# Attention groups written as one sequence of 100 TensorE steps, with bank rings that run on over groups

## The edit

The order of a group's 100 steps is one string (`s` score head, `m` maxima unit, `t` turn, `v` value unit). TensorE, ScalarE and GpSimd all go through it. The banks of `m` and `t` are counted over the whole run of groups, and so are the three banks of `s`. The `v` steps no longer stand after every fourth `s` throughout. The first maxima of a group's run (16 of the next group) and the places of the first turns are written as constants.

```diff
-    LEAD = 3
-    SHARES = (0.3, 0.18, 0.18, 0.18, 0.16)
...
-    PERIOD = -(-len(ITEMS) // M_BANKS) * M_BANKS
...
-    S_PERIOD = -(-SU * QPK // S_BANKS) * S_BANKS
...
+    ORDER = ("mmsssmvsmmsmsmmsvmsmsmmsmsmvsmmss"
+             "mmsmvtmssmsmmmsvsmsmmsmmssvsmsmsm"
+             "smsmsvsmmssmmvtmmsmssmvmmssmmsvmsm")
+    FIRST_MAXIMA = 16
+    FIRST_TURNS = (26, 11)
...
+    RING = first_steps + [step for g in range(GROUPS) for step in steps(g) if step[0] in "mt"]
+    BANK = {step: i % M_BANKS for i, step in enumerate(RING)}
+    BANK_USER = dict(zip(RING[M_BANKS:], RING))
...
-            before = s_user(u * QPK + h)
-            if not (g == 0 and before < 0):
-                pe.wait_ge(exp_done, n * QPK + before - u * QPK + 1)
+            if n >= S_BANKS:
+                pe.wait_ge(exp_done, n - S_BANKS + 1)
...
         def group(g):
...
+            for kind, n in steps(g):
+                if kind == "s":
+                    s_head(n)
+                elif kind == "m":
+                    maximum_scores(pe, n)
+                elif kind == "t":
+                    turn_shift(pe, n)
+                else:
+                    u = n % SU
+                    value_unit(g, u)
...
         for g in range(GROUPS):
-            group(g)
+            for kind, n in steps(g):
+                if kind == "s":
+                    exponentials(n)
+                    if ended:
+                        take_sums(*ended.pop())
+                elif kind == "t":
+                    take_shift(n)
+                elif kind == "v" and n % SU in CHUNK_LAST:
+                    ended.append((g, CHUNK_LAST.index(n % SU)))
...
+        def group(g):
+            for kind, n in steps(g):
+                if kind == "s":
+                    mask_behind(n)
+                elif kind == "m" and n % MU == MU_HALF + 1:
+                    split_maxima(n // MU, 0)
+                elif kind == "m" and n % MU == MU - 1:
+                    split_maxima(n // MU, 1)
+                elif kind == "v" and n % SU == STAGE_AT and g < LAST:
+                    pool.wait_ge(pv_done, g * SU + len(probs))
+                    stage_values(g + 1)
```

More of the change, by code:

```diff
@@ L1269, in attention_programs @@
-    FIRST_ITEMS = sum(len(slot) for u in order[:LEAD] for slot in PLACES[u])
-    PERIOD = -(-len(ITEMS) // M_BANKS) * M_BANKS
-    TURN_AT = [turn_first, SU - LEAD + 1]
-    assert AHEAD * QPK <= ITEMS.index(("turn", 1)) < FIRST_ITEMS
-    assert turn_first < SU - LEAD and ITEMS.index(("turn", 1)) < ITEMS.index(("turn", 0))
-    S_PERIOD = -(-SU * QPK // S_BANKS) * S_BANKS
[L1277 to L1295, removed]
+    LAST = GROUPS - 1
+    ORDER = ("mmsssmvsmmsmsmmsvmsmsmmsmsmvsmmss"
+             "mmsmvtmssmsmmmsvsmsmmsmmssvsmsmsm"
+             "smsmsvsmmssmmvtmmsmssmvmmssmmsvmsm")
+    FIRST_MAXIMA = 16
@@ new lines, in attention_programs, with steps @@
+    FIRST_TURNS = (26, 11)
+    LEAD_IN = 1
+    FIRST_HEADS = (AHEAD + LEAD_IN) * QPK
+    assert [ORDER.count(kind) for kind in "smtv"] == [SU * QPK, MU, QC, SU]
+    def steps(g):
+        count = dict.fromkeys("smtv", 0)
+        for kind in ORDER:
+            n = count[kind]
+            count[kind] += 1
+            if kind == "s":
+                n += (g * SU + AHEAD) * QPK
+                taken = not FIRST_HEADS <= n < GROUPS * SU * QPK
+            elif kind == "m":
+                n += (g + 1) * MU + FIRST_MAXIMA
+                taken = n >= GROUPS * MU
+            elif kind == "t":
+                n += (g + 1) * QC
+                taken = n >= GROUPS * QC
+            else:
+                n += g * SU
+                taken = n < LEAD_IN
+            if not taken:
+                yield kind, n
@@ L1297, in sb @@
+    first_steps = [*(("m", n) for n in range(FIRST_TURNS[0])), ("t", 0), *(("m", n) for n in range(FIRST_TURNS[0], MU + FIRST_TURNS[1])),
+                   ("t", 1), *(("m", n) for n in range(MU + FIRST_TURNS[1], MU + FIRST_MAXIMA))]
+    RING = first_steps + [step for g in range(GROUPS) for step in steps(g) if step[0] in "mt"]
+    BANK = {step: i % M_BANKS for i, step in enumerate(RING)}
+    BANK_USER = dict(zip(RING[M_BANKS:], RING))
     def sb(name, shape, dt):
@@ L1337, in attention_programs @@
     banks_free, last_parts, v_ready = earlier
-    LAST = GROUPS - 1
     WEIGHTS_AT = 2
-    LEAD_IN = 1
     FIRST_SCORES = M_BANKS
     LAST_PARTS = {3: 0, 7: 1, 15: 2}
-    S_FROM = ITEMS.index(("turn", 0)) + 13
-    assert (AHEAD + LEAD_IN) * QPK <= (len(ITEMS) - S_FROM) // 2 + ITEMS.index(("turn", 1))
+    S_FROM = 38
+    STAGE_AT = LEAD_IN
+    assert FIRST_HEADS <= (MU - S_FROM + 1) // 2 + FIRST_TURNS[1]
     PAIR_AFTER = {1: 0, 2: 1, 5: 2, 6: 3}
@@ L1349, in attention_programs @@
     SPLIT = {GROUPS // 2 + 3: (0, 1), GROUPS // 2 + 4: (2, 3), GROUPS // 2 + 6: (4, 5)}
[L1351 to L1380, removed]
@@ new lines, in wait_bank, with maximum_scores @@
+    def wait_bank(pe, step):
+        if step in BANK_USER:
+            kind, n = BANK_USER[step]
+            pe.wait_ge(m_taken if kind == "m" else shift_t_ready, n + 1)
+    def maximum_scores(pe, n):
+        g, m = divmod(n, MU)
+        t, h, kc, cols = M_UNITS[m]
+        if m == 0:
+            pe.wait_ge(m_loaded[g % 2], 16 * 2 * (g // 2 + 1))
+        wait_bank(pe, ("m", n))
+        pe.matmul(m_ps[BANK["m", n]][:, :cols], mq[g % 2][:, h, t * P:(t + 1) * P], mk[g % 2][:, kc * N:kc * N + cols],
+                  start=True, stop=True).then_inc(m_done, 1)
@@ L1382, in first_scores, with turn_shift @@
+    def turn_shift(pe, n):
+        pe.wait_ge(shift_ready, n + 1)
+        wait_bank(pe, ("t", n))
+        for t in range(TPC):
+            last = pe.transpose(t_ps[BANK["t", n]][:, t * P:(t + 1) * P],
+                                shift[n % QC][:, t, :, :].rearrange("p h s -> p (h s)"), ident_bf[:])
+        last.then_inc(t_done, 1)
     def first_scores(pe):
         banks_free(pe, "m")
-        for i in range(FIRST_SCORES):
-            m_item(pe, 0, i)
+        for n in range(FIRST_SCORES):
+            maximum_scores(pe, n)
@@ L1388, in tensor, with s_head @@
     def tensor(pe):
-        def s_head(g, u, h):
-            n = g * SU + u
+        def s_head(n):
+            g, u, h = n // (SU * QPK), n // QPK % SU, n % QPK
             qc, pieces = S_UNITS[u]
@@ L1395, in s_head @@
                 pe.wait_ge(shift_loaded[qc], 16 * QPK * (g + 1))
-            before = s_user(u * QPK + h)
-            if not (g == 0 and before < 0):
-                pe.wait_ge(exp_done, n * QPK + before - u * QPK + 1)
+            if n >= S_BANKS:
+                pe.wait_ge(exp_done, n - S_BANKS + 1)
             for kb, q0, w, at in pieces:
-                last = pe.matmul(s_ps[(u * QPK + h) % S_BANKS][:, at:at + w], sk[g % 2][:, kb * P:(kb + 1) * P],
+                last = pe.matmul(s_ps[n % S_BANKS][:, at:at + w], sk[g % 2][:, kb * P:(kb + 1) * P],
                                  sq[g % 2][:, h, qc * N + q0:qc * N + q0 + w], start=True, stop=True)
@@ L1421, in group @@
         def group(g):
[L1422 to L1443, removed]
+            for kind, n in steps(g):
+                if kind == "s":
+                    s_head(n)
+                elif kind == "m":
+                    maximum_scores(pe, n)
+                elif kind == "t":
+                    turn_shift(pe, n)
+                else:
+                    u = n % SU
+                    value_unit(g, u)
+                    if g == LAST and u in PAIR_AFTER:
+                        if PAIR_AFTER[u] == 0:
+                            pe.wait_ge(m_taken, GROUPS * MU)
+                            pe.wait_ge(shift_t_ready, GROUPS * QC)
+                        output.project(pe, PAIR_AFTER[u])
+                    if g == LAST and u == TURN_AFTER:
+                        normed.transpose(pe, 0)
@@ L1445, in tensor @@
         pe.sem_inc(pv_done, len(probs))
         heads = 0
-        for i in range(FIRST_SCORES, len(ITEMS)):
-            m_item(pe, 0, i)
-            if i >= S_FROM and (i - S_FROM) % 2 == 0 and heads < AHEAD * QPK:
+        for kind, n in first_steps[FIRST_SCORES:]:
+            if kind == "t":
+                turn_shift(pe, n)
+                continue
+            maximum_scores(pe, n)
+            if n >= MU or (n >= S_FROM and (n - S_FROM) % 2 == 0):
                 if heads == 0:
                     banks_free(pe, "s")
-                s_head(0, heads // QPK, heads % QPK)
-                heads += 1
@@ L1454, in tensor @@
[L1454 to L1459, removed]
+                if heads < FIRST_HEADS:
+                    s_head(heads)
+                    heads += 1
         for u in range(LEAD_IN):
@@ L1466, in m_unit @@
         t, h, kc, n = M_UNITS[m]
-        bank = ITEMS.index(("max", m)) % M_BANKS
+        bank = BANK["m", g * MU + m]
         top_of = maxima[:, h, t, kc:kc + 1]
@@ L1522, in scalar, with exponentials, take_shift @@
     def scalar(act):
-        def exponentials(g, u, h):
```

(67 more changed lines are left out.)

## The computation

```python
scores = jnp.einsum('bhqd,bhkd->bhqk', q, k_rep) / scale
scores = jnp.where((kpos > qpos)[None, None], -jnp.inf, scores)
attn = jax.nn.softmax(scores, axis=-1)
out = jnp.einsum('bhqk,bhkd->bhqd', attn, v_rep)
return out.transpose(0, 2, 1, 3).reshape(B, T, C) @ Wo + bo
```

## Baseline

| | before |
|---|---|
| median of 3 runs | 848.17 us (848.09 to 850.52) |
| profiled execution, its own time | 849.15 us |
| span of the profile | 847.4 us |
| TensorE matmul busy | 791.7 us, 93% |
| VectorE busy | 738.5 us, 87% |
| ScalarE busy | 490.9 us, 58% |
| GpSimd busy | 255.8 us, 30% |

### Profiler output for the unedited kernel

The page is one execution under the profiler, slowest core; times in us unless marked ns, Lnnn a source line. Parts: engine busy times, 40 slices in busy tenths (PEclk is TensorE's granted clock), DMA queues, the critical chain, the costliest instruction groups (busy, mean ns, idle before and its releaser), DMA issues.

```text
span 847.4 us, 15693 instructions
## 1 busy us (share of the span) xinstructions
PE 791.7 (93%) x5119; PEld 465.0 (55%) x5168; DVE 738.5 (87%) x1922; ACT 490.9 (58%) x961; POOL 255.8 (30%) x331
## 2 busy tenths in 40 slices
PE   4999999988789999999999999999999899999996
PEld 3678887966423333333333333333333358888886
DVE  3989999988899888988889898988998249999997
ACT  6444344223246777787777777787778643443442
POOL 1143433067711221312212221245214210435330
PEclk9999999999879999999999999999999999999999
DMA  8100000046923320333113320632123000000001
GB/s 288 52 0 2 1 1 0 1 131 187 300 54 75 79 65 21 86 79 77 39 44 78 80 68 15 175 80 75 36 56 93 14 14 1 1 26 2 26 1 50
DMA packets 32786, 52.31 MB, mean 62 GB/s; under 512 B 3680, under 2 KB 19936, under 8 KB 31552
## 3 DMA queue, kind: packets, MB, share of 16 engines
q1 hardware_dynamic: 32640, 51.23, 21.9%
q10 hardware_dynamic: 64, 0.07, 0.0%
HBM read 20.94 MB, written 15.47 MB: 43 GB/s over the span
## 4 chain that ended last, share of the span: by engine, by line
PE 64%; DVE 19%; ACT 8%; issue 5%; POOL 2%; DMA 1%; another core or an unknown queue 0%; PEldq 0%; PEld 0%; DVEq 0%; SPq 0%; ACTq 0%; POOLq 0%
PE att_o_ps L1416 16%; PE att_m_ps L1379 14%; PE att_s_ps L1400 14%; PE ffn_gate L218 6%; PE ffn_up L218 6%; PE ffn_y_ps L351 5%; ACT att_probs L1528 4%; DVE ffn_hs L524 2%; DVE ffn_h L566 2%; DVE ffn_xn L181 1%; PE out_y_ps L1179 1%; DVE att_maxima L1474 1%; DVE ffn_pair_max L498 1%; POOL qkv_turned L878 1%; DVE ffn_rank L510 1%
## 5 line engine op out<-in xcount | busy, mean ns | idle before, releaser
L1528 ACT ACTIVATE att_probs<-att_s_ps 128x512 f32<-128x512 f32 (+1 forms) x640 | 308.0, 555 | 112.9 <-PE att_s_ps L1400 96.1
L1471 DVE CUSTOM_DVE_ANT_0 att_scratch<-att_m_ps,att_causal 128x512 bf16<-128x512 f32 (+3 forms) x512 | 234.0, 485 | 28.3 <-PE att_m_ps L1379 25.8
L1379 PE MATMUL att_m_ps<-mk,mq 128*128 128x512 bf16 (+3 forms) x736 | 229.6, 333 | 15.6 <-DVE att_maxima L1471 9.1
L1400 PE MATMUL att_s_ps<-sq,sk 128*128 128x512 bf16 (+3 forms) x751 | 212.8, 328 | 7.3 <-ACT att_probs L1528 4.0
L1474 DVE TENSOR_REDUCE att_maxima<-att_m_ps 128x1 f32<-128x512 f32 x256 | 175.7, 686 | 11.8 <-PE att_m_ps L1379 10.5
L1416 PE MATMUL att_o_ps<-att_probs,att_vs 128*32 128x512 f32 (+3 forms) x1536 | 157.0, 496 | 0.2
L1581 POOL TENSOR_SCALAR_AFFINE_SELECT att_probs<-att_probs 128x512 f32<-128x512 f32 x128 | 79.0, 634 | 237.1 <-ACT att_probs L1528 237.1
L1379 PEld LDWEIGHTS att_m_ps<-mk,mq 128*128 128x128 bf16 x768 | 72.8, 98 | 114.6 <-DVE att_maxima L1471 50.8
L1400 PEld LDWEIGHTS att_s_ps<-sq,sk 128*128 128x128 bf16 x768 | 71.5, 98 | 112.8 <-ACT att_probs L1528 74.7
L630 POOL TENSOR_TENSOR ffn_hs_lo<-ffn_hs,ffn_hs_hi 128x512 fp32r<-128x512 f32 x48 | 76.6, 1622 | 106.6 <-ACT ffn_hs_hi L427 106.6
L454 ACT ACTIVATE ffn_a<-ffn_h 128x512 f32<-128x512 f32 x64 | 40.5, 633 | 107.7 <-DVE ffn_h L566 107.7
(11 more groups left out here) (116 smaller groups left out, 1174.9 us busy)
## 6 DMA issues: line engine op xcount, KB each, us to landing
q_rows<-qkv_parts SPq DMA_DIRECT2D x24, 384.0 KB, 4.8
mq<-q_rows SPq DMA_DIRECT2D x16, 576.0 KB
sq<-mq SPq DMA_DIRECT2D x16, 576.0 KB
k_rows<-qkv_parts SPq DMA_DIRECT2D x12, 192.0 KB, 3.4
mk<-k_rows SPq DMA_DIRECT2D x16, 144.0 KB
sk<-mk SPq DMA_DIRECT2D x16, 144.0 KB
sq<-att_shift_t SPq DMA_DIRECT2D x128, 2.0 KB
out_num<-att_sums SPq DMA_DIRECT2D x128, 16.0 KB
```

Source lines behind the costliest of these rows:

```text
L1379: pe.matmul(m_ps[bank][:, :n], mq[g % 2][:, h, t * P:(t + 1) * P], mk[g % 2][:, kc * N:kc * N + n], start=True, stop=True).then_inc(m_done, 1)
L1400: last = pe.matmul(s_ps[(u * QPK + h) % S_BANKS][:, at:at + w], sk[g % 2][:, kb * P:(kb + 1) * P], sq[g % 2][:, h, qc * N + q0:qc * N + q0 ...
L1471: dve.tensor_tensor_reduce(out=scratch[bank][:, :n], in0=m_ps[bank][:, :n], in1=causal[:, N - n:], scale=1.0, scalar=LOWEST, op0=ALU.add, ...
L1528: act.activation(probs[u % len(probs)][:, h, SPAN[u]], s_ps[(u * QPK + h) % S_BANKS][:, SPAN[u]], ACT.Exp, scale=SCALE).then_inc(exp_done, 1)
```

## Forecast, written ahead of the run

TensorE was taken to bound the kernel: about 26.3 us of work and roughly 0.6 us of stall in a 26.9 us group. Removing about 0.6 us a group, 9 us over 15 groups, gave 839 us, range 827 to 852.

## On the chip

The kernel now needs 1.7% less time.

The changed kernel takes 833.96 us (median of 4 runs, 833.51 to 835.13) against 848.59 us before (848.09 to 850.52): the ratio is 0.9832, 95% interval 0.9818 to 0.9847.

The account below looks back on a forecast made before the run.

Parts of the forecast that it names:

- TensorE sets the pace: Steady groups: TensorE bounds a group of 26.9 us; VectorE, needing about 24.4 us of those, is close behind.
- about 0.6 to 1.4 us of a group is stall: TensorE in a group: roughly 0.6 us stall by the sum of its work, 1.4 by the gaps in one group's timeline.
- The undisturbed group: A steady group with no TensorE stall: scores, value work and two turns, about 26.3 us.
- The scores: Both kinds of score matmuls on TensorE: 36 widths of 512 columns each a group, 2 x 7.6 us.
- The value work: TensorE's value units: nine 512-column widths in ten units, 9.6 us a group, 1.07 us per 512 columns.
- the share of the stall that goes: All stall gone over 15 groups would give 9 to 21 us; 9 us taken, about 0.6 us a group.
- VectorE's small slack: VectorE, busy 22.65 us of 25, should with the new orders of ScalarE and GpSimd keep part of the stall.
- the 0.40 us before a 512-wide maxima unit: Maxima weight load waiting for VectorE to free a bank, near the next group's ring restart: 410.43 to 410.83 us.
- The other side: Fixed order packs wide maxima too closely for VectorE or makes ScalarE wait: 0.5 us a group more, 856 us; slower: chance 0.21.

## Afterwards

### Why the prediction was right, and where its reasons were not

**The main cause.** The order of the 100 steps shortens a group from 27.16 to 26.19 us, and from the first to the last copy of the sums the groups take 415.9 us instead of 429.5; the kernel gains 14.6 us. With the old order put back, and everything else of the change kept, the kernel took 848.74 us: the whole gain is gone. The old order makes TensorE stall in five places of a group: 0.34 and 0.08 us waiting for VectorE to free a bank of maxima, 0.30, 0.15 and 0.05 us waiting for ScalarE to free a bank of scores, 0.92 us in all. In an ordinary group of the new order TensorE does not wait any more: when VectorE took its maxima over half of the columns, the group stayed at 26.19 us, while with the old order it went from 27.15 to 26.80.

**Right: TensorE sets the pace, and about 0.6 to 1.4 us of a group is stall.** The change took out 0.97 us a group. The undisturbed group had been put at 26.3 us; the one reached has 26.19. That the sum came so close is in part luck. The scores were put at 15.2 us and take about 15.6 (36 widths at 0.216 us, twice). The value work was put at 9.6 us from a busy time of 1.07 us for 512 columns, whose end is modelled; from start to start it is 1.00 us, or 0.88 with a turn behind it, and about 8.9 in all. The two errors partly cancel.

**Too small: the share of the stall that goes.** The prediction kept part of it for VectorE's small slack and took 9 us of 9 to 21. The groups gave 13.6 us, and almost nothing was kept: VectorE waited for TensorE 19.0 us between 265 and 615 us instead of 31.4. It is busy 22.95 us of 25, about 24 of a group, and that fits into 26.19 when the maxima reach it evenly.

**Wrong: where the stall comes from.** The prediction saw rightly that the 0.40 us before a 512-wide maxima unit are a wait for VectorE, but it put them near the place where the bank ring begins anew and reuses a bank two steps old. The unit is the fifth step of the ring that begins anew there, and its bank was last used four steps before, with either ring. With rings that run on and the old order the gap stood unchanged, and the kernel took 848.74 us; with half of the columns of VectorE's maxima left out as well it shrank to 0.08 us beyond what the columns need. The gaps of 0.15 and 0.30 us that wait for ScalarE, where score heads follow each other closely after a value unit, the prediction did not have.

**Missed: the two parts need each other.** With the new order and rings that begin anew the kernel took 865.69 us, 17 us more than before: TensorE waited about 1 us at the first maxima unit and 0.9 us at the first score head of each group. The rings alone bring nothing, the order alone costs; together they bring 14.6 us.

**The other side did not come.** A fixed order that packs wide maxima too closely for VectorE, or makes ScalarE wait, was to cost 0.5 us a group. Such orders are near at hand: the new first 60 steps before the old last 40 took 855.11 us, and there TensorE stood 0.79 us a group before a value unit until ScalarE had copied the sums.

**What stays open.** The gaps of the old order are known one by one, but no rule came out of them for what a moved step brings. Moving two value units forward by a score head removed 0.45 us of waits for ScalarE, and the group stayed at 27.24 us: 0.31 came back as waits for VectorE, and 0.2 is time that TensorE itself lost, because the turn no longer stood directly behind its value unit. With half of the columns of VectorE's maxima left out as well it came to 26.71. Why a value unit is 0.11 us shorter with a turn behind it is not shown, nor what the 2.0 us are that the end lost in the profiled run.

### What to carry to other kernels

When one engine's sequence feeds two others through small rings of buffers, a stall that is removed at one place can come back where the next ring runs dry, and a moved step can cost the engine itself time: three moved steps gained nothing here, while the whole cycle rearranged gained 14.6 us. Treat the order as one cycle, seam included; add up the start-to-start distances of one cycle against what the columns need, so that waits and the engine's own losses are told apart; and ask by a cheaper neighbour (here a third of its busy time less) whether the sequence still waits for it. And judge a restart of a ring together with the order around it: it cost nothing with the old order and 2 us a group with the new one.

### What the runs showed of the hardware

Alternating weight loads and matmuls took time nearly in proportion to the columns: 0.21 to 0.22 us from one 512-wide start to the next, 0.11 for 256 columns and 0.05 to 0.06 for 128, with a weight load before each at a granted clock of 1.00, the level of 2.4 GHz. A weight load of a score or maxima step that need not wait started with the matmul before it (with the old order a load began at 409.21 us together with the maxima matmul before it, and its own head followed at 409.37); one that had to wait for its bank showed as the gap itself: it started at 415.38 us, and so did its matmul. The Trainium skill says under "TensorE: Matmul & The Clock Gate", section "Architectural detail: the array is 16× 32×32, not 1× 128×128", that TensorE can pull weight loads ahead of matmuls in flight. The traces agree as far as one load goes: between maxima and scores the next load was seen ahead, and in the places shown none passed a load that waited.

A value unit (f32 matmuls with weights of 128x32, four heads side by side) was 0.11 us shorter when the four transposes of a turn came next than when a score or maxima matmul did: 0.46 against 0.57 us for 256 columns (410.33 to 410.79 with the old order; 409.99 to 410.56 with two value units moved), 0.88 against 1.00 for 512 with the new order (404.57 to 405.45; 396.12 to 397.12). About 0.10 us were lost before every value unit, and 0.09 before a turn that stood apart from one.
